# Selective scan on eight cores: four direct pairs instead of eight, end states copied by GpSimd two pairs at a time

## The chip, the cores and the metric

One Trainium2 chip, all 8 cores, one launch. Each core runs the same program on its own share. The metric is device microseconds of the slowest core. Layer 0 is computed by every core for one whole image (two images, four cores each); the later layers are split further.

## What is computed

Four layers. Only the selective scan of layer 0 matters here (batch, direction k of 4, 256 channels d, 16 states n, 4096 tokens l):

```
xs    = [x, x_t, flip(x), flip(x_t)]              # rows, columns, and both reversed
dts, Bs, Cs = split(x_proj_w @ xs)                # 8 + 16 + 16 rows
delta = softplus(dt_w @ dts + dt_b)
h[l]  = exp(delta[l] * A) * h[l-1] + (delta[l] * xs[l]) * B[l]     # A: [256, 16]
y[l]  = sum_n h[l] * C[l]  +  D * xs[l]
```

The four directions' y are added at their places; layer norm, a gate and a projection follow. `x` here is the output `xc` of a 3x3 depthwise convolution with silu.

## The kernel before, in words

`conv_branch` makes `xc` (128 partitions x 2 halves x 64 x 64) in 8 chunks of 512 tokens. VectorE adds five of the nine taps (L459), ScalarE applies silu (L529).

`selective_scan` then runs T = 32 steps t, a direction k = t // 8 and a chunk of 512 tokens each. A step has 16 pairs n. A pair is four channel groups' worth of (32 channels x 4 states = 128 partitions) twice, f = 0 and 1, so two scans of 128x512 on VectorE (`tensor_tensor_scan`, L1027), one after the other. Every scan needs two streams:

- the decay exp(delta * A), which ScalarE makes from `d_rep` (delta, replicated over states by DMA) at L936, into a ring of four buffers, two in PSUM (`ps_da`) and two in SBUF (`da_sb`);
- the inflow u * B. Odd pairs are "turned": ScalarE scales token-major rows of u by B into `ub_tok` (L884, sixteen 128x256 instructions for a group of four pairs), and TensorE transposes them into `ps_inflow` (L716, 8 transposes a pair). Even pairs are "direct": an elementwise product of `u_rep` (an alias of `xt`) and `b_rep`, 128x1024, written into the pair's own h buffer (L640). Five of the eight direct pairs are made by GpSimd (`POOL_N`), four pairs ahead of its other work, and three (n = 0, 8, 12) by VectorE, just ahead of the scan before.

After a pair's scans ScalarE copies its end state (128x2) into `state` (`save`, L895; the scan of the same pair one step later starts from it). GpSimd waits for that copy and multiplies the pair's h by C in place (L1057, 128x1024). TensorE sums over the states into `ps_y` (L733), LAG = 3 pairs behind, and that releases one of HR = 8 h buffers. At the start of a step TensorE puts the old y into `ps_y` (L728), after ScalarE has put the last step's `ps_y` away (`put_y`, L900, in pair PUT = 3 of the next step).

Beside this, each step prepares the next: TensorE projects `xc` (L656, read from SBUF, with a stride in directions 1 and 3), transposes B rows (L664), expands dt (L676) and transposes u (L689); ScalarE does relu (L805), abs (L811), exp (L817), log (L825), square (L833) and copies (L839, L846, L789, L796); VectorE joins delta and makes u (L977 to L994, after pairs 2 and 7). All of it passes through one PSUM bank `ps_p` and one bank `ps_u`.

Nothing reorders instructions: each engine works through its own program in the order of the code, and only semaphores join them. SyncE's queue holds the DMAs of a step in this order: rows of B and C to DRAM, B of half 0, C of groups 0 and 1, then for each quarter q four copies of delta and four of u, B of half 1, C of groups 2 and 3; each is preceded by the waits for its buffer.

At the start of the scan y is set to D * x: VectorE L965 and L968 with TensorE L742 between, chunk by chunk.

Of the kernel before, what the change touches and what calls it, by code (L numbers as in the profile page):

```python
# [41 lines left out]
HALF = PAIRS // 2  # L42
KINDS = 2
POOL_N = (2, 4, 6, 10, 14)
DVE_PAIRS = HALF - len(POOL_N)
POOL_LEAD = 4
NEXT = 8
HR = 8
RING = 4
LAG = 3  # L50
PUT = 3
# [299 lines left out]
def conv_branch(nc, b, xt, cm, wa, gscale, gshift, xc, chosen, operators):  # L351
# [3 lines left out]
    with ExitStack() as ctx:  # L355
# [13 lines left out]
        half_done = p.sem("half_done")  # L369
        S4, K, ALLM = chosen.S4, chosen.K, chosen.ALLM  # L370
# [12 lines left out]
        with nc.Block() as block:  # L383
            @block.sync
            def _(sp):
# [10 lines left out]
                sp.wait_ge(m_stored, 32)  # L396

# [115 lines left out]
            def _(act):  # L513
# [17 lines left out]

                put(0)
# [7 lines left out]
def selective_scan(nc, b, cm, wa, xproj, xd, dtw, xc, y, staged, xt, x_cm, dtw_all):  # L540
# [6 lines left out]
    with ExitStack() as ctx:  # L547
# [11 lines left out]
        ub = [p.sb(f"ub_tok{s}", [P, TILES, BLOCKS, QN * DB]) for s in range(2)]  # L559
# [3 lines left out]
        b_rep = p.sb("b_rep", [P, 2, CH])  # L563
        h = [p.sb(f"h{s}", [P, 2, CH]) for s in range(HR)]
# [4 lines left out]
        ps_r = [p.ps(f"ps_inflow{f}", [P, CH]) for f in range(2)]  # L569
        da = [p.ps(f"ps_da{f}", [P, CH]) for f in range(2)] + [p.sb(f"da_sb{f}", [P, CH]) for f in range(2)]  # L570
        names = """a_clamped d_ready a_exp a_ready y_started xd_ready rows_ready bt_turned bt_copied dt_ready
            abs_ready relu_ready e_ready ln_ready sq_ready far_ready near_ready log_ready delta_ready u_ready u_turned
            u_tok_ready turned rows_stored da_ready dbx_ready pool_dbx_ready
            scanned state_saved hc_ready y_summed y_added x_loaded high_turned dtw_loaded joined""".split()
        (a_clamped, d_ready, a_exp, a_ready, y_started, xd_ready, rows_ready, bt_turned, bt_copied, dt_ready,
         abs_ready, relu_ready, e_ready, ln_ready, sq_ready, far_ready, near_ready, log_ready, delta_ready, u_ready, u_turned,
         u_tok_ready, turned, rows_stored, da_ready, dbx_ready, pool_dbx_ready,
         scanned, state_saved, hc_ready, y_summed, y_added, x_loaded, high_turned, dtw_loaded, joined) = (p.sem(name) for name in names)
        ub_ready = [p.sem(f"ub_ready{s}") for s in range(2)]
# [3 lines left out]
        b_loaded = [p.sem(f"b_loaded{g}") for g in range(2)]  # L583
# [18 lines left out]
        def place_of(n):  # L602

            return n // HALF, n % HALF // KINDS

        def group_of(n):

            return KINDS * (n // HALF) + n % KINDS

        def is_turned(n):  # L610
            return n % KINDS == 1

        def turned_before(t, n):

            return t * HALF + n // KINDS

        def dve_before(t, n):

            return t * DVE_PAIRS + sum(not is_turned(i) and i not in POOL_N for i in range(n))

        def pool_before(t, n):

            return t * len(POOL_N) + sum(i in POOL_N for i in range(n))

        def wait_direct(eng, t, n):

            if dve_before(t, n + 1):
                eng.wait_ge(dbx_ready, dve_before(t, n + 1))
            if pool_before(t, n + 1):
                eng.wait_ge(pool_dbx_ready, pool_before(t, n + 1))  # L630

        def scale_direct(eng, t, n):

            hf, q = place_of(n)
            x = t * PAIRS + n
            if x >= HR:
                eng.wait_ge(y_summed, 2 * (x - HR) + 2)
            eng.wait_ge(u_loaded[q], 16 * QN * (t + 1))
            eng.wait_ge(b_loaded[hf], 16 * (t + 1))
            return eng.tensor_tensor(h[x % HR][:, :, :], u_rep[:, q], halves(b_rep[:, hf, :], 2), ALU.mult)  # L640
# [5 lines left out]
        with nc.Block() as block:  # L646
            @block.tensor
            def _(pe):
                def project(t):

                    if t == 2:
                        pe.wait_ge(bt_copied, 2)
                    elif t:
                        pe.wait_ge(u_tok_ready, 2 * max(1, t - 1))
                    for half in range(2):
                        mm = pe.matmul(ps_u[0:XD, :], xproj[:, t // CB, half, :], piece(xc, t, half),  # L656
                                       start=(half == 0), stop=(half == 1))
                    mm.then_inc(xd_ready, 1)
# [33 lines left out]
                def prepare(n, t):  # L692
                    if n == 4 and t + 1 < T:
                        expand_dt(t + 1, 1)
                    if n == 10 and t + 2 < T:
                        expand_dt(t + 2, 0)
                    if n in (9, 11) and t + 1 < T:
                        turn_u(t + 1, (9, 11).index(n))
                    if n == 13 and t + 3 < T:
                        project(t + 3)  # L700
                    if n == 15 and t + 3 < T:
                        turn_b(t + 3)

                def turn(t, n):
# [3 lines left out]
                    hf, q = place_of(n)  # L708
                    if q == 0:
                        pe.wait_ge(ub_ready[hf], t + 1)  # L710
                    for f in range(2):
                        x = t * PAIRS + n
                        if x >= KINDS:
                            pe.wait_ge(scanned, 2 * (x - KINDS) + f + 1)
                        for i in range(TILES):
                            mm = pe.transpose(ps_r[f][:, i * P:(i + 1) * P], ub[hf][:, i, f * QUADS + q, :], identity)  # L716
                        mm.then_inc(turned, 1)

                def add_y(t, n):

                    x = t * PAIRS + n
                    if n == 0:
                        if t:
                            pe.wait_ge(y_added, t)
                        else:
                            pe.wait_ge(y_started, 1 + CB)
                        for half in range(2):
                            pe.matmul(ps_y[:, half, :], identity, piece(y, t, half), start=True, stop=False)  # L728
                    pe.wait_ge(hc_ready, x + 1)
                    hf, q = place_of(n)  # L730
                    for f in range(2):
                        part = (q + QUADS // 2 * f) % QUADS
                        pe.matmul(ps_y[part * DB:(part + 1) * DB, f, :], cm("sum4"), h[x % HR][:, f, :],  # L733
                                  start=False, stop=(n >= PAIRS - KINDS * QUADS + KINDS * q + 1)).then_inc(y_summed, 1)

                def turn_high(c):

                    if c >= 2:
                        pe.wait_ge(y_started, c)
                    part = xc[:, 1, c * ROWS:(c + 1) * ROWS, :]  # L740
                    for lo, hi in ((0, P // 2), (P // 2, P)):
                        mm = pe.matmul(ps_y[lo:hi, c % 2, :], identity[:, P // 2 - lo:P - lo], part, start=True, stop=True)  # L742
                    mm.then_inc(high_turned, 1)

                for c in range(CB):
                    turn_high(c)
# [27 lines left out]
            def _(act):  # L774
# [16 lines left out]
                def copy_b(t):  # L791

                    act.wait_ge(bt_turned, t + 1)
                    if t >= 3:
                        act.wait_ge(ub_ready[1], t - 2)
# [45 lines left out]
                def copy_u(t, part):  # L841

                    act.wait_ge(u_turned, 2 * t + part + 1)
                    if t:
                        act.wait_ge(ub_ready[1], t)
# [3 lines left out]
                def prepare(n, t):  # L849
                    if n == 0 and 0 < t < T - 2:  # L850
                        copy_b(t + 2)
                    if n == 1 and t + 1 < T:
                        log_dt(t + 1, 0)
                        square_dt(t + 1, 0)
                    if n in (4, 9) and t + 1 < T:
                        copy_delta(t + 1, (4, 9).index(n))
                    if n == 5 and t + 1 < T:
                        relu_dt(t + 1, 1)
                        abs_dt(t + 1, 1)
                    if n == 6 and t + 1 < T:  # L860
                        exp_dt(t + 1, 1)
                        log_dt(t + 1, 1)
                    if n == 7 and t + 1 < T:
                        square_dt(t + 1, 1)
                    if n == 11 and t + 2 < T:
                        relu_dt(t + 2, 0)
                        abs_dt(t + 2, 0)
                    if n == 13 and t + 2 < T:
# [2016 lines left out]
```

## Time and profile before

| what | value |
|---|---|
| median of three runs | 3130.12 us (3125.85 to 3202.1) |
| the profiled execution's own time | 3122.62 us |
| span of its slowest core | 3120.8 us |
| spans of the eight cores | 3094.6 to 3120.8 us |
| busy in the span | PE 76%, VectorE 80%, ScalarE 72%, GpSimd 65% |
| granted TensorE clock | 0.863 to 0.871 of full speed |

A row of the profile names a line of the kernel, the engine, the output and inputs with their shapes, a count, the busy time, the mean time of one, and the engine's idle time just before such instructions with what ended it. Time outside the span is 1.8 us, so the span is nearly the whole of the time.

### The profile page before, as it was taken

The numbers are of one execution on the slowest core, as the hardware profiler recorded it, in microseconds if no ns is written. First come the engines' busy times: TensorE is split into PE (matmuls) and PEld (weight loads), VectorE is DVE, ScalarE is ACT, GpSimd is POOL, SyncE is SP. The second block draws the span as 40 slices with busy tenths as digits, with TensorE's granted clock in tenths as the row PEclk, the third lists the DMA queues.
The fourth block names the chain that finished last, engine by engine and source line by source line (L and its number), as shares of the span: only waits on it lengthen the run. The fifth ranks groups of instructions, "written<-read, shape, count | busy, mean of one in ns | idle before, by whom it ended". The sixth has DMA issues, their size and how long they took to land. (4 is left out here: it accounts for less than half of the span.)

```text
span 3120.8 us, 42511 instructions; the slowest of 8 cores (3094.6 to 3120.8 us)
## 1 busy us (share of the span) xinstructions
PE 2376.4 (76%) x13857; PEld 1218.6 (39%) x13857; DVE 2490.0 (80%) x2828; ACT 2248.4 (72%) x4231; POOL 2014.3 (65%) x937
## 2 busy tenths in 40 slices
PE   6667767768777767777776666776999999977766
PEld 3222222222222222222222222343799999943223
DVE  6778999999999999899999996774566666568883
ACT  2278787878888887888877775366466776659993
POOL 3269999999999999999999887000466555400001
PEclk9777887888888887888888878998999999989997
DMA  6053444535344443535344342003344444100000
GB/s 201 38 125 93 112 114 97 123 81 131 95 116 110 103 120 90 129 86 128 98 112 111 79 115 58 18 1 81 90 83 86 86 86 86 35 13 1 1 1 7
DMA packets 145021, 260.56 MB, mean 83 GB/s; under 512 B 22664, under 2 KB 81688, under 8 KB 143264
## 3 DMA queue, kind: packets, MB, share of 16 engines
q1 hardware_dynamic: 144800, 257.85, 34.8%
q8 instruction: 110, 1.80, 0.3%
q14 instruction: 111, 0.91, 0.1%
HBM read 112.40 MB, written 11.14 MB: 40 GB/s over the span
## 5 line engine op out<-in xcount | busy, mean ns | idle before, releaser
L1057 POOL TENSOR_TENSOR h<-h,c_rep 128x1024 f32<-128x1024 f32 x512 | 1200.4, 2370 | 105.6 <-ACT state L895 105.4
L1027 DVE TENSOR_TENSOR_SCAN h<-da_sb,state,ps_inflow 128x512 f32<-128x512 f32 x448 | 546.1, 1259 | 59.3 <-issue 32.3
L733 PE MATMUL ps_y<-h,common_sb 128*32 128x512 f32 x2048 | 576.0, 737 | 17.2 <-POOL h L1057 17.2
L1027 DVE TENSOR_TENSOR_SCAN h<-ps_da,state,h 128x512 f32<-128x512 f32 x448 | 547.0, 1262 | 40.4 <-issue 34.4
L716 PE MATMUL ps_inflow<-common_sb,ub_tok 128*128 128x128 f32 x2048 | 378.6, 328 | 260.5 <-DVE h L1027 259.4
L640 POOL TENSOR_TENSOR h<-xt,b_rep 128x1024 f32<-128x1024 f32 x160 | 461.7, 2885 | 69.5 <-DMA xt<-poly 67.4
L716 PEld LDWEIGHTS ps_inflow<-common_sb,ub_tok 128*128 128x128 f32 x2048 | 267.5, 165 | 566.4 <-DVE h L1027 305.4
L2044 DVE TENSOR_TENSOR z_lo<-s_ps_z,z_hi 128x512 fp32r<-128x512 f32 x512 | 318.0, 684 | 196.0 <-ACT z_hi L2015 196.0
L884 ACT ACTIVATE ub_tok<-u_rows,b_tok 128x256 f32<-128x256 f32 x1024 | 452.1, 497 | 3.9 <-ACT u_rows L846 0.4
L2015 ACT ACTIVATE z_hi<-s_ps_z 128x512 fp32r<-128x512 f32 x512 | 265.0, 604 | 156.5 <-PE s_ps_z L1960 156.5
L2052 POOL TENSOR_TENSOR x_lo<-x_in,x_hi 128x512 fp32r<-128x512 f32 x32 | 41.2, 1287 | 464.7 <-ACT x_hi L2000 464.7
L895 ACT ACTIVATE state<-h 128x2 f32<-128x2 f32 x512 | 102.6, 200 | 328.8 <-DVE h L1027 327.6
L936 ACT ACTIVATE da_sb<-d_rep,neg_a 128x512 f32<-128x512 f32 x512 | 338.6, 710 | 0.0
L936 ACT ACTIVATE ps_da<-d_rep,neg_a 128x512 f32<-128x512 f32 x512 | 330.7, 680 | 0.0
L1981 PE MATMUL s_ps_o<-z_hi,m_hi 128*128 128x256 f32 x1024 | 303.2, 296 | 0.2 <-DVE z_lo L2044 0.2
L1982 PE MATMUL s_ps_o<-z_lo,m_hi 128*128 128x256 f32 x1024 | 289.8, 283 | 0.0
L1983 PE MATMUL s_ps_o<-z_hi,m_lo 128*128 128x256 f32 x1024 | 289.1, 282 | 0.0
L2620 POOL TENSOR_TENSOR gpart<-glate 128x256 f32<-128x256 f32 x8 | 5.8, 725 | 398.1 <-ACT glate L2575 397.7
L2269 ACT ACTIVATE th<-th 128x4096 f32<-128x4096 f32 (+3 forms) x80 | 235.9, 3022 | 7.5 <-DVE th L2324 7.5
L2324 DVE TENSOR_SCALAR th<-g_rep,f_bias 128x1024 f32<-128x1024 f32 (+7 forms) x320 | 188.6, 655 | 41.9 <-PE ps_s L2303 41.5
L640 DVE TENSOR_TENSOR h<-xt,b_rep 128x1024 f32<-128x1024 f32 x96 | 200.0, 2083 | 7.6 <-DMA xt<-poly 7.6
L1981 PEld LDWEIGHTS s_ps_o<-z_hi,m_hi 128*128 128x128 f32 x1024 | 195.5, 191 | 17.2 <-DVE z_lo L2044 0.4
(354 smaller groups left out, 4042.1 us busy)
## 6 DMA issues: line engine op xcount, KB each, us to landing
d_rep<-delta SPq DMA_DIRECT2D x512, 128.0 KB, 3.1
xt<-poly SPq DMA_DIRECT2D x512, 128.0 KB, 3.0
c_rep<-staged_bc SPq DMA_DIRECT2D x128, 256.0 KB
phi_in<-phi_table SPq DMA_DIRECT2D x128, 256.0 KB, 6.0
b_rep<-staged_bc SPq DMA_DIRECT2D x64, 256.0 KB
x_in<-x_rows SPq DMA_DIRECT2D x128, 64.0 KB, 5.9
xt<-in_x_cm_dram SPq DMA_DIRECT2D x8, 512.0 KB, 7.9
m_plus<-in_m_plus_dram SPq DMA_DIRECT2D x4, 1024.0 KB, 6.1
```

Source lines behind the costliest of these rows:

```text
L640: return eng.tensor_tensor(h[x % HR][:, :, :], u_rep[:, q], halves(b_rep[:, hf, :], 2), ALU.mult)
L716: mm = pe.transpose(ps_r[f][:, i * P:(i + 1) * P], ub[hf][:, i, f * QUADS + q, :], identity)
L733: pe.matmul(ps_y[part * DB:(part + 1) * DB, f, :], cm("sum4"), h[x % HR][:, f, :], start=False, stop=(n >= PAIRS - KINDS * QUADS + KINDS * ...
L884: ins = act.activation(ub[hf][:, i, :, part * DB:(part + 1) * DB], u_tok[:, i, :].rearrange("p (g c) -> p g c", c=DB), ACT.Copy, scale=b_t ...
L936: act.activation(da[v % RING][:, :], d_rep[:, q, f, :], ACT.Exp, scale=neg_a[:, t // CB, f, n:n + 1]).then_inc(da_ready, 1)
L1027: dve.tensor_tensor_scan(h[x % HR][:, f, order], da[v % RING][:, order], inflow, start, ALU.mult, ALU.add).then_inc(scanned, 1)
L1057: pool.tensor_tensor(h[x % HR][:, :, :], h[x % HR][:, :, :], halves(c_rep[:, g, :], 2), ALU.mult).then_inc(hc_ready, 1)
L1981: pe.matmul(out, hi, z, start=(kh == 0 and k == 0 and kind == 0), stop=False)
L1982: pe.matmul(out, hi, rest, start=False, stop=False)
L1983: mm = pe.matmul(out, lo, z, start=False, stop=(kh == 1 and k == KH - 1 and kind == 1))
L2015: act.activation(columns_of(z_hi, c, tile).bitcast(R32), bank(c, tile), ACT.Copy).then_inc(z_rounded, 1)
L2044: dve.tensor_tensor(columns_of(z_lo, c, tile).bitcast(R32), bank(c, tile), columns_of(z_hi, c, tile), ALU.subtract).then_inc(z_split, 1)
```

## The change

Pairs are renumbered by two tables, and only group 0 is direct:

```
-HALF = PAIRS // 2
-KINDS = 2
-POOL_N = (2, 4, 6, 10, 14)
+GROUP = (0, 1, 1, 1, 0, 1, 2, 2, 0, 2, 2, 3, 0, 3, 3, 3)
+QUAD = (0, 0, 1, 2, 1, 3, 0, 1, 2, 2, 3, 0, 3, 1, 2, 3)
+DIRECT_N = (0, 4, 8, 12)
 POOL_LEAD = 4
-HR = 8
-RING = 4
-LAG = 3
-PUT = 3
+HR = 6
+LAG = 4
+PUT = 5
```

Buffers: three `ub_tok` instead of two; `b_rep` for one group instead of two; two `direct` buffers, so that a direct inflow no longer lies in h; six h buffers in one tile; the decay of a turned pair goes to one of four `da_sb` (SBUF), that of a direct pair to `ps_even`, a pair of PSUM banks that also takes the inflow of even turned pairs; odd pairs' inflow goes to `ps_odd`.

```
+def decay(t, n, f):
+    return da_sb[turned_before(t, n) % 2 * 2 + f] if is_turned(n) else ps_even[f]
+def inflow_bank(n, f):
+    return (ps_odd if n % 2 else ps_even)[f]
```

ScalarE no longer saves states, and `scale_turned` has three groups a step (group 2 in pairs 0 to 4, group 3 in 5 to 9, group 1 of the next step in 11 to 15):

```
-                        if x:
-                            save(x - 1)
-                        if n < NEXT:
-                            scale_turned(t, 1, part_of(QN * TILES, n, NEXT))
-                        elif n >= NEXT + 2 and t + 1 < T:
...
-                            scale_turned(t + 1, 0, part_of(QN * TILES, n - NEXT - 2, PAIRS - NEXT - 2))
+                        if n < 10:
+                            scale_turned(t, 2 + n // 5, part_of(QN * TILES, n % 5, 5))
+                        elif n >= 11 and t + 1 < T:
...
+                            scale_turned(t + 1, 1, part_of(QN * TILES, n - 11, 5))
```

GpSimd makes all direct inflows, and copies the end states:

```
+                def scale_direct(t, n):
+                    x, v = t * PAIRS + n, direct_before(t, n)
+                    q = QUAD[n]
+                    if v >= 2:
+                        pool.wait_ge(scanned, 2 * (x - 2 * PAIRS // len(DIRECT_N)) + 2)
+                    pool.wait_ge(u_loaded[q], 16 * QN * (t + 1))
+                    pool.wait_ge(b_loaded, 16 * (t + 1))
+                    pool.tensor_tensor(direct[v % 2][:, :, :], u_rep[:, q], halves(b_rep[:, :], 2), ALU.mult).then_inc(dbx_ready, 1)
...
+                        if n % 2 == 0:
+                            pool.wait_ge(scanned, 2 * (x + 1) + 2)
+                            pool.tensor_copy(state[:, :, n:n + 2],
+                                             h_all[:, x % HR:x % HR + 2, :, last].rearrange("p s f -> p f s")).then_inc(state_saved, 1)
...
-                        pool.wait_ge(state_saved, x + 1)
+                        pool.wait_ge(state_saved, x // 2 + 1)
                         pool.tensor_tensor(h[x % HR][:, :, :], h[x % HR][:, :, :], halves(c_rep[:, g, :], 2),
                                            ALU.mult).then_inc(hc_ready, 1)
```

`xc` no longer stays in SBUF through the scan. The convolution stores it to DRAM in row order (eight stores of 512 KB, and the block of the convolution ends only when they have landed) and, through ScalarE copies into the memory of y, in column order (one store of 4 MB). The scan loads contiguous chunks of 512 KB, one for u (`xw`) and one for the projection (`xp`), each once a step:

```
+                    act.dma_start(xc_maps[0][:, :, c * CH:(c + 1) * CH],
+                                  xc[:, :, c * ROWS:(c + 1) * ROWS, :].rearrange("p f h w -> p f (h w)")).then_inc(rows_kept, 16)
+                    act.activation(xc_cols[:, :, :, c * ROWS:(c + 1) * ROWS].rearrange("p f w h -> p f h w"),
+                                   xc[:, :, c * ROWS:(c + 1) * ROWS, :], ACT.Copy).then_inc(cols_ready, 1)
```

The first setting of y to D * x goes: a diagonal `skip` (three 128-column instructions on VectorE) is TensorE's stationary operand in the first eight steps, with `xw` as the moving one, in place of the identity and y. The work that prepares the next step moves later by one pair in most cases (expand dt in pairs 5 and 11, u in 10 and 12, projection in 14, B rows in 0). SyncE's order becomes: rows, C of group 1, all of u, B, `xw`, all of delta, `xp`, C of groups 0, 2 and 3.

## Rows read from the trace of the kernel before

**Rows 1.** The page's first part: busy time of each engine in the span.

```profile
PE 2376.4 (76%) x13857; PEld 1218.6 (39%) x13857; DVE 2490.0 (80%) x2828; ACT 2248.4 (72%) x4231; POOL 2014.3 (65%) x937
```

**Rows 2.** Windows view: stretch, length, busy PE, PEld, DVE, ACT, POOL, clock, DMA, GB/s.

```profile
312.00:1560.00 1248.00, 911.80 (x3496) 324.33 (x3496) 1153.92 (x1035) 1015.73 (x2231) 1186.26 (x484) 0.82 0.45 108
```

**Rows 3.** Line L900, in the windows 312 to 624 and 1248 to 1560 us.

```profile
L900 ACT ACTIVATE y_b<-ps_y x6: 1005/1007/1008, 350.0 to 621.7; 128x1024 f32<-128x1024 f32 x6
...
L900 ACT ACTIVATE y_b<-ps_y x6: 1005/1006/1917, 1272.6 to 1544.3; 128x1024 f32<-128x1024 f32 x6
```

**Rows 4.** Groups of instructions by line and form, 312 to 1560 us.

```profile
L1057 POOL TENSOR_TENSOR h<-h,c_rep 128x1024 f32<-128x1024 f32 x368 | 861.4, 2366 | 59.8 <-ACT state L895 59.6
L733 PE MATMUL ps_y<-h,common_sb 128*32 128x512 f32 x1472 | 417.4, 741 | 5.5 <-POOL h L1057 5.5
...
L1027 DVE TENSOR_TENSOR_SCAN h<-da_sb,state,ps_inflow 128x512 f32<-128x512 f32 x320 | 390.1, 1259 | 43.5 <-issue 26.5 <-ACT da_sb L936 17.0
L640 POOL TENSOR_TENSOR h<-xt,b_rep 128x1024 f32<-128x1024 f32 x116 | 339.4, 2926 | 1.9 <-ACT state L895 1.7 <-issue 0.2
L884 ACT ACTIVATE ub_tok<-u_rows,b_tok 128x256 f32<-128x256 f32 x736 | 325.3, 497 | 2.9 <-ACT u_rows L846 0.4
L716 PE MATMUL ps_inflow<-common_sb,ub_tok 128*128 128x128 f32 x1472 | 268.0, 325 | 164.8 <-DVE h L1027 163.9
...
L640 DVE TENSOR_TENSOR h<-xt,b_rep 128x1024 f32<-128x1024 f32 x69 | 130.5, 1891 | 0.0
L895 ACT ACTIVATE state<-h 128x2 f32<-128x2 f32 x368 | 73.7, 200 | 216.0 <-DVE h L1027 215.6
...
L728 PE MATMUL ps_y<-y_b,common_sb 128*128 128x512 f32 x92 | 70.8, 905 | 77.6 <-ACT y_b L900 77.6
```

**Rows 5.** GpSimd in order of time: start, length, instruction.

```profile
1006.42 2.35 POOL L640 TENSOR_TENSOR h<-xt,b_rep 128x1024 f32<-128x1024 f32 x1
1008.73 9.34 POOL L1057 TENSOR_TENSOR h<-h,c_rep 128x1024 f32<-128x1024 f32 x4
1018.00 3.37 POOL L640 TENSOR_TENSOR h<-xt,b_rep 128x1024 f32<-128x1024 f32 x1
```

**Rows 6.** VectorE in order of time.

```profile
1016.61 2.56 DVE L640 TENSOR_TENSOR h<-xt,b_rep 128x1024 f32<-128x1024 f32 x1
```

**Rows 7.** ScalarE in order of time.

```profile
1002.84 1.91 ACT L900 ACTIVATE y_b<-ps_y 128x1024 f32<-128x1024 f32 x1
...
1008.53 0.21 ACT L895 ACTIVATE state<-h 128x2 f32<-128x2 f32 x1 [1.92 <-DVE h L1027]
1008.64 0.89 ACT L884 ACTIVATE ub_tok<-u_rows,b_tok 128x256 f32<-128x256 f32 x2
...
1012.04 0.67 ACT L805 ACTIVATE relu<-ps_p,wa_sb 128x512 f32<-128x512 f32 x1
```

**Rows 8.** TensorE in order of time.

```profile
1004.80 3.68 PE L728 MATMUL ps_y<-y_b,common_sb 128*128 128x512 f32 x4 [3.39 <-ACT y_b L900]
...
1010.12 1.09 PE L676 MATMUL ps_p<-xd_rows,dt_w 8*128 8x512 f32 x2
1011.14 1.09 PE L716 MATMUL ps_inflow<-common_sb,ub_tok 128*128 128x128 f32 x8
...
1030.12 1.97 PE L716 MATMUL ps_inflow<-common_sb,ub_tok 128*128 128x128 f32 x8
```

**Rows 9.** GpSimd's groups over the whole span, the short ones.

```profile
L2621 POOL TENSOR_TENSOR gpart<-gpart 128x128 f32<-128x128 f32 x8 | 3.6, 456 | 0.6
...
L2877 POOL MEMSET const-float32-1.0<- 128x1 f32 x1 | 0.1, 100 | 0.0
```

**Rows 10.** Start of the scan: ScalarE in order of time.

```profile
126.99 1.28 ACT L775 ACT_TABLE_LOAD   x1 [2.19 <-PEq L383]
```

**Rows 11.** The same: TensorE.

```profile
139.42 1.88 PE L656 MATMUL ps_u<-xc_b,xproj_sb 128*40 128x512 f32 x4
```

**Rows 12.** The page's sixth part: DMA issues, KB each, us from issue to landing.

```profile
xt<-in_x_cm_dram SPq DMA_DIRECT2D x8, 512.0 KB, 7.9
```

More of the change, by code:

```diff
@@ L558, in selective_scan @@
         u_tok = p.sb("u_rows", [P, TILES, 2 * P])
-        ub = [p.sb(f"ub_tok{s}", [P, TILES, BLOCKS, QN * DB]) for s in range(2)]
+        ub = [None] + [p.sb(f"ub_tok{g}", [P, TILES, BLOCKS, QN * DB]) for g in range(1, NG)]
+        xw = [p.sb(f"xc_weigh{s}", [P, 2, CH]) for s in range(2)]
+        xp = p.sb("xc_project", [P, 2, CH])
+        skip = p.sb("skip_diag", [P, 2, P])
         d_rep = p.sb("d_rep", [P, QUADS, 2, CH])
@@ L562, in selective_scan @@
         c_rep = p.sb("c_rep", [P, NG, CH])
-        b_rep = p.sb("b_rep", [P, 2, CH])
-        h = [p.sb(f"h{s}", [P, 2, CH]) for s in range(HR)]
+        b_rep = p.sb("b_rep", [P, CH])
+        h_all = p.sb("h_all", [P, HR, 2, CH])
+        h = [h_all[:, s] for s in range(HR)]
+        direct = [p.sb(f"direct{s}", [P, 2, CH]) for s in range(2)]
         state = p.sb("state", [P, 2, PAIRS])
@@ L582, in selective_scan @@
         c_loaded = [p.sem(f"c_loaded{g}") for g in range(NG)]
-        b_loaded = [p.sem(f"b_loaded{g}") for g in range(2)]
+        b_loaded = p.sem("b_loaded")
         T = KD * CB
@@ L733, in add_y @@
                         pe.matmul(ps_y[part * DB:(part + 1) * DB, f, :], cm("sum4"), h[x % HR][:, f, :],
[L734 to L746, printed above, removed]
+                                  start=False, stop=(n == last_of(QUAD, q))).then_inc(y_summed, 1)
                 project(0)
@@ L1017, in scan @@
                             dve.wait_ge(turned, 2 * turned_before(t, n) + f + 1)
-                            inflow = ps_r[f][:, order]
+                            inflow = inflow_bank(n, f)[:, order]
                         else:
-                            inflow = h[x % HR][:, f, order]
+                            inflow = direct[direct_before(t, n) % 2][:, f, order]
                         if x >= HR:
@@ L1024, in scan @@
                         if t % CB:
[L1025 removed]
+                            dve.wait_ge(state_saved, (x - PAIRS) // 2 + 1)
                             start = state[:, f, n:n + 1]
[L1027 removed]
+                        dve.tensor_tensor_scan(h[x % HR][:, f, order], decay(t, n, f)[:, order], inflow, start,
                                                ALU.mult, ALU.add).then_inc(scanned, 1)
```

292 lines of the change are left out of this document (156 added, 136 removed).

## The prediction

> **What bounds the kernel now.** I read the page's busy times first: four engines between 65 and 80% of the span, no single bound [rows 1]. The scan fills 178 to 1933 us, more than half of it, so I took a stretch of its inside. The reader is to see there that GpSimd is busy 1186.3 of 1248 us (95%) and VectorE 1153.9 (92%), with ScalarE at 81% and TensorE at 73% [rows 2]. Line L900 runs once a step: 271.7 us over five steps in either window, 54.34 us a step [rows 3]. So the stretch holds 22.97 steps, and a step costs GpSimd 51.6, VectorE 50.2, ScalarE 44.2 and TensorE 39.7 us of 54.34. GpSimd's 2.7 idle us a step are nearly all one wait, for the end state that ScalarE copies (59.8 us in 23 steps), and ScalarE sits 216.0 us waiting to make that copy, for VectorE's scan [rows 4]. GpSimd and VectorE thus take turns as the bound, 2.7 and 4.1 us a step below full.
>
> **VectorE.** The change takes three L640 a step away. They occupied 130.5 us, 5.7 a step [rows 4]. What remains is 44.5 us: 32 scans of 390.1 / 320 = 1.22 us, 39.0 a step [rows 4], and the ten instructions that join delta. VectorE is then the loosest but one.
>
> **GpSimd.** Direct products go from five to four a step. And they get shorter. An L640 takes 2.35 us at 1006.42 but 3.37 at 1018.00; the mean is 2.93 [rows 4, 5]. The difference is VectorE's own L640, issued at 1016.61 and ended at 1019.17: it began while GpSimd was in its four L1057 (to 1018.07) and took 2.56 us, and GpSimd's next product was 1.02 us late [rows 5, 6]. The two shut each other out. After the change VectorE has no instruction with both inputs in SBUF beside GpSimd's: each scan has one input in PSUM and one in SBUF. So I count 20 instructions of 9.34 / 4 = 2.335 us [rows 5] = 46.7 us a step.
>
> Eight copies are added, of four elements a partition, with a wait for their own end before the next product, which a direct product covers in half of the pairs. No row shows such a copy. From below: a memset of one element takes 0.10 us; from above: a 128x128 product, 0.456, and instructions in a chain with their own waits leave 0.6 / 8 = 0.08 us between them [rows 9]. So a copy costs 0.10 to 0.54 with its gap; I take 0.28, nearer the memset, since four elements are nearer to one than to 128. That is 2.2 us a step (0.8 to 4.3). GpSimd: 48.9 us (47.5 to 51.0).
>
> [...]
>
> **ScalarE.** It loses sixteen saves: one starts at 1008.53 and the next instruction at 1008.64, so 0.11 us each, 1.8 a step [rows 7]; more important, it loses the wait in them. It gains sixteen 128x256 scalings (three groups for two). Two take 0.89 us end to end with a mean of 0.497 [rows 4, 7], so each after the first adds 0.40: 6.4 us. 44.2 - 1.8 + 6.4 = 48.8 us, level with GpSimd.
>
> But ScalarE works in order and there is one chain that comes back to it. `put_y` frees `ps_y`; TensorE then loads the old y (or skip times xw), adds pair 0, expands dt into `ps_p`, and only then can relu run. In the trace `put_y` ends at 1004.75, TensorE follows at 1004.80, dt is expanded at 1011.21: 6.5 us [rows 7, 8]. From means: 70.8 / 23 = 3.1 for the loading, 417.4 / 368 = 1.1 for a pair of sums [rows 4], 1.09 for dt [rows 8], and about 0.3 of joints: 5.6. Now this was hidden, since relu (L805, at 1012.04 [rows 7]) came behind ScalarE's waits for scans. After the change ScalarE has between `put_y` (pair 5) and relu (pair 6): six scalings (2.4), a copy of delta (0.5) and one pair's decays (1.2), 4.1 us. It waits 1.5 to 2.4 us; I take 2.0. With 0.6 for its other small waits (DMAs, and unevenness that two pairs of lead don't absorb), ScalarE's round is 48.8 + 2.0 + 0.6 = 51.4 us, and GpSimd's, with 48.9, lies under it.
>
> **TensorE.** Four more turned pairs, 32 transposes: at 268.0 / 1472 = 0.182 us, 5.8 a step [rows 4], so 45.5 us. Eight transposes take 1.09 us at the upper clock level and 1.97 at the lower [rows 8]; the stretch had 0.82 granted [rows 2]. A busier TensorE has less idle ahead of each such burst. It runs in lockstep with the scans: the transposes of pair n+1 wait for the scan of pair n-1, then stand behind the sums of pair n-5, which wait for GpSimd. At 45.5 of 51.4 I add 0.4 us for stalls handed on to VectorE that nobody absorbs.
>
> **Buffers and queues.** Six h buffers instead of eight: GpSimd has six or seven products to do (14.0 to 16.3 us) from the end of the product that frees pair x's buffer to the copy that needs scans x and x+1; sums, transposes and the four scans in between take about 1.1 + 1.1 + 4.9 us. It holds. The copy waits for two pairs instead of one, which costs nothing while GpSimd is behind. On SyncE's queue all of u goes ahead of delta, and u's last quarter waits for direct pair 12, made at GpSimd's pair 8. The next product that needs it is four pairs (9.3 us) later, and decay of pair 0 later still; a quarter of u or delta is 512 KB in four pieces, and 512 KB land in 7.9 us [rows 12]. 512 KB twice, less 256 KB once, is 0.77 MB more than the 5.9 MB of a step now (108 GB/s by 54.34 us), at a DMA share of 0.45 [rows 2]. Cost nothing; if that cover goes, each us of lateness in delta is one us of the step.
>
> **Start.** Silu ends at 124.8 and the scan's block begins at 126.99 [rows 10]; projection starts only at 139.42 [rows 11], behind the setting of y, which goes. In its place come the last 512 KB store, the same 2.2 us of joint, and a 512 KB load; a 512 KB transfer lands in 7.9 us [rows 12]: 124.8 + 7.9 + 2.2 + 7.9 = 142.8, 3.4 us later. The 4 MB store beside it may add a few. The ScalarE copies in the convolution lie in its idle time. I take +3.
>
> **Sum.** 51.4 + 0.4 = 51.8 us a step, 2.5 less than 54.34; by 32 steps 81 us. From the profiled execution's own 3122.6: 3122.6 - 81 + 3 = 3045. That execution lay 7.5 us under the median of the runs (3130.1) and 3.2 under their lowest; I add 4 for a typical run: **3049 us**, 2.6% less.
>
> **Rivals.**
> *Everything is absorbed.* TensorE stays at its upper level, where loading and sums take little over half, the chain fits into ScalarE's 4.1 us, and a step is GpSimd's 48.9 plus 0.6: 49.5. Saves 4.8 by 32 = 155 us: 2975. For it: engines kept waiting today mostly for each other. Against: each step still idles TensorE at `put_y`.
> *The copy is dear or GpSimd is starved.* At 0.54 us a copy and with today's 2.7 idle, GpSimd takes 51.0 + 2.7 = 53.7: saves 0.6 by 32 = 20 us, 3110, within 2%. [...] For it: such waits are what GpSimd has now. Against: the slots waited for VectorE, which loses 5.7 us.
> *ScalarE becomes the bound and slower than today's.* It idled 54.3 - 44.2 = 10.1 us a step. If of that more than 5.5 stay, 48.8 + 5.5 is today's step and beyond is slower. At the lower clock level for the whole chain (3.7 + 2.0 + 2.0 less 4.1 of cover, 3.6), with late u and a wait for `put_y` of 1 us each and transposes at 1.97 a pair making VectorE late by 1.5 more, a step is 56: +1.7 by 32, 3185. Against: the waits were for scans that will now be earlier.
>
> **Chances.** Forecast (50.8 to 52.8 a step) 0.47, absorbed 0.2, dear or starved 0.18, ScalarE slower 0.15. The measurement tells about 2%. The line at 2% faster is 3067, 52.4 a step: all of the absorbed case and four fifths of the forecast, 0.58. Slower by over 2% (3193) is less than the last rival's half with its tail, 0.1. The rest, 0.32, is within 2%. The range, 2970 to 3130, leaves out that rival's most and the lowest tenth.
>
> **What would show it.** Right: L900 every 51 to 52.5 us; GpSimd's L640 all at 2.35 us; a copy at 0.1 to 0.46; no VectorE L640; ScalarE busy some 95% of the stretch, its longest idle in front of relu. Wrong: GpSimd above 97% busy (copy dearer), or idle before its copies for scans that waited for decays (ScalarE bound) or for transposes (TensorE), or ScalarE idle for delta from the DMA.

## The result and the profile after

The changed kernel takes 3197.7 us (median of four runs), against 3136.5 us before: 1.0202 times as long, with a 95% interval of 1.0172 to 1.0232. The kernel is slower; whether by more than 2% the interval leaves open. I had forecast 3049 us. In some executions one die is granted a lower clock and takes longer: ratios compare executions without that, and where a profile has it, its rows are of a core of the other die.

The page, its slowest core and first part:

```profile
span 3203.3 us, 44683 instructions; the slowest of 8 cores (3176.3 to 3203.3 us)
...
PE 2440.2 (76%) x14849; PEld 1321.4 (41%) x14849; DVE 2286.5 (71%) x2726; ACT 2416.0 (75%) x4239; POOL 1893.1 (59%) x1161
```

The same stretch of the scan as in [rows 2], with the same columns, and the put of y, once a step as in [rows 3]:

```profile
312.00:1560.00 1248.00, 910.20 (x4040) 377.65 (x4040) 985.06 (x924) 1075.69 (x2133) 1050.38 (x617) 0.83 0.50 117
```

```profile
L904 ACT ACTIVATE y_b<-ps_y x22: 1005/1015/1923, 318.3 to 1510.3; 128x1024 f32<-128x1024 f32 x22
```

Twenty-one intervals take 1192.0 us, 56.76 us a step, where it was 54.34 [rows 3]. The stretch holds 21.99 steps, so a step costs GpSimd 47.8 us, VectorE 44.8, ScalarE 48.9 and TensorE 41.4. No engine is over 87% busy. The reader is to see that every engine does less than the step lasts by nearly 8 us or more: the work came out near the forecast, the waits did not.

Groups of the same stretch (those that answer to [rows 4]; saves are now L1056 and the direct products L1047):

```profile
L1063 POOL TENSOR_TENSOR h_all<-h_all,c_rep 128x1024 f32<-128x1024 f32 x352 | 824.2, 2364 | 55.1 <-DMA c_rep<-staged_bc 42.3
L893 ACT ACTIVATE ub_tok<-u_rows,b_tok 128x256 f32<-128x256 f32 x1056 | 454.6, 499 | 2.5
...
L1047 POOL TENSOR_TENSOR direct<-xt,b_rep 128x1024 f32<-128x1024 f32 x89 | 210.0, 2359 | 47.6 <-DMA b_rep<-staged_bc 38.7 <-DVE h_all L1025 8.5 <-POOL state L1056 0.4
...
L1025 DVE TENSOR_TENSOR_SCAN h_all<-ps_even,state,direct 128x512 f32<-128x512 f32 x158 | 193.4, 1265 | 105.2 <-issue 86.7 <-ACT ps_even L942 16.8 <-PE ps_y L754 1.7
L1025 DVE TENSOR_TENSOR_SCAN h_all<-da_sb,state,ps_even 128x512 f32<-128x512 f32 x158 | 193.0, 1262 | 76.4 <-PE ps_even L733 69.0 <-ACT da_sb L942 5.9
...
L942 ACT ACTIVATE ps_even<-d_rep,neg_a 128x512 f32<-128x512 f32 x176 | 114.0, 681 | 90.3 <-DMA d_rep<-delta 90.3
...
L1056 POOL COPY state<-h_all 128x4 f32<-128x4 f32 x176 | 33.9, 193 | 94.9 <-DVE h_all L1025 94.8
...
L815 ACT ACTIVATE relu<-ps_p,wa_sb 128x512 f32<-128x512 f32 x44 | 29.9, 680 | 50.2 <-PE ps_p L693 50.2
```

The copy for two pairs takes 193 ns. Direct products take 2.36 us each, all of them. New are waits of a size that the kernel before did not have: the decay of a direct pair for `d_rep` (90.3 us, 4.1 a step), the scan of an even turned pair for its transposes (69.0 us in this row, 3.1 a step), relu for the expanded dt (50.2 us, 2.3), GpSimd for B (1.8 a step) and C (1.9), and GpSimd's copies for the scans (4.3). VectorE's largest idle time is none of these by name: 105.2 us before the scans of direct pairs, most of it under "issue". The rows in order of time below show what it is.

**Where delta is late.** SyncE's queue in one step (start, length, instruction):

```profile
1020.13 10.08 SPq L1115 DMA_DIRECT2D xt<-poly  x16
1030.26 0.58 SPq L1076 DMA_DIRECT2D b_rep<-staged_bc  x1
1030.88 0.59 SPq L1096 DMA_DIRECT2D xc_weigh<-staged_xc  x1
1031.57 10.77 SPq L1115 DMA_DIRECT2D d_rep<-delta  x16
```

and ScalarE's first decay of the next step, with the scan that uses it:

```profile
1041.36 1.30 ACT L942 ACTIVATE ps_even<-d_rep,neg_a 128x512 f32<-128x512 f32 x2 [3.38 <-DMA d_rep<-delta]
1042.14 2.46 DVE L1025 TENSOR_TENSOR_SCAN h_all<-ps_even,state,direct 128x512 f32<-128x512 f32 x2 [4.36 <-issue]
```

Sixteen replications of u take 10.08 us, 0.63 us an issue, and begin when u is made; then come B, the 512 KB for the next u, and only then delta, whose first quarter is issued at 1031.57. Its decay starts at 1041.36, after 3.38 us of idling, and the scan of pair 0 follows at 1042.14, after VectorE has idled 4.36 us. The profile names no releaser there, but the scan starts just behind the first of the two decays. In the kernel before, the same queue put delta's first quarter ahead of u and one quarter of u between each two of delta:

```profile
1028.08 2.47 SPq L1087 DMA_DIRECT2D d_rep<-delta  x4
1030.66 2.43 SPq L1087 DMA_DIRECT2D xt<-poly  x4
1033.19 2.44 SPq L1087 DMA_DIRECT2D d_rep<-delta  x4
```

The transfers take longer too. By the two pages, a copy of delta landed 3.1 us after its issue before the change and lands 6.0 us after it now (the second line is the changed kernel's):

```profile
d_rep<-delta SPq DMA_DIRECT2D x512, 128.0 KB, 3.1
d_rep<-delta SPq DMA_DIRECT2D x512, 128.0 KB, 6.0
```

**Where the put of y holds the scans.** ScalarE, TensorE and VectorE at the start of a step:

```profile
999.18 1.91 ACT L904 ACTIVATE y_b<-ps_y 128x1024 f32<-128x1024 f32 x1
...
1008.01 0.69 ACT L815 ACTIVATE relu<-ps_p,wa_sb 128x512 f32<-128x512 f32 x1 [2.95 <-PE ps_p L693]
```

```profile
1001.14 3.78 PE L748 MATMUL ps_y<-y_b,common_sb 128*128 128x512 f32 x4 [4.51 <-ACT y_b L904]
1004.85 1.92 PE L754 MATMUL ps_y<-h_all,common_sb 128*32 128x512 f32 x4
1006.70 1.28 PE L693 MATMUL ps_p<-xd_rows,dt_w 8*128 8x512 f32 x2
1007.91 1.09 PE L733 MATMUL ps_even<-common_sb,ub_tok 128*128 128x128 f32 x8
```

```profile
1008.66 2.45 DVE L1025 TENSOR_TENSOR_SCAN h_all<-da_sb,state,ps_even 128x512 f32<-128x512 f32 x2 [4.58 <-PE ps_even L733]
```

After the put (999.18 to 1001.09) TensorE loads the old y (3.78 us), sums pair 0, expands dt and only then transposes pair 6. VectorE has idled 4.58 us before that pair's scan at 1008.66, and ScalarE 2.95 before relu at 1008.01.

**The start.** TensorE's first projection:

```profile
147.96 3.63 PE L673 MATMUL ps_u<-xc_weigh,xproj_sb 128*40 128x512 f32 x4 [27.84 <-DMA xc_weigh<-staged_xc]
```

It was at 139.42 [rows 11]. The load it waits for is issued at 130.90, just behind the 4 MB store of the column map on ScalarE's queue, and takes 17.3 us to land.

### The profile page after: what moved, and what is told of

Same layout as the page of the kernel before. It is cut to its first block and busy times, and to the rows that moved or that the text cites. A ratio compares the mean times of both kernels' runs of the same rounds, so it can differ in the third digit from the quotient of the medians.

```text
span 3203.3 us, 44683 instructions; the slowest of 8 cores (3176.3 to 3203.3 us)
## 1 busy us (share of the span) xinstructions
PE 2440.2 (76%) x14849; PEld 1321.4 (41%) x14849; DVE 2286.5 (71%) x2726; ACT 2416.0 (75%) x4239; POOL 1893.1 (59%) x1161
## 5 line engine op out<-in xcount | busy, mean ns | idle before, releaser
L1063 POOL TENSOR_TENSOR h_all<-h_all,c_rep 128x1024 f32<-128x1024 f32 x512 | 1199.1, 2364 | 72.3 <-DMA c_rep<-staged_bc 53.5
L893 ACT ACTIVATE ub_tok<-u_rows,b_tok 128x256 f32<-128x256 f32 x1536 | 661.0, 499 | 3.6
L754 PE MATMUL ps_y<-h_all,common_sb 128*32 128x512 f32 x2048 | 539.1, 693 | 80.3 <-POOL h_all L1063 80.1
L1025 DVE TENSOR_TENSOR_SCAN h_all<-da_sb,state,ps_odd 128x512 f32<-128x512 f32 x448 | 546.5, 1261 | 60.8 <-ACT da_sb L942 44.0
L733 PE MATMUL ps_odd<-common_sb,ub_tok 128*128 128x128 f32 x2048 | 338.2, 304 | 131.9 <-DVE h_all L1025 129.7
L1047 POOL TENSOR_TENSOR direct<-xt,b_rep 128x1024 f32<-128x1024 f32 x128 | 301.9, 2359 | 157.4 <-DMA b_rep<-staged_bc 145.0
L1025 DVE TENSOR_TENSOR_SCAN h_all<-ps_even,state,direct 128x512 f32<-128x512 f32 x224 | 274.2, 1265 | 157.7 <-issue 120.0
L733 PEld LDWEIGHTS ps_odd<-common_sb,ub_tok 128*128 128x128 f32 x2048 | 246.4, 154 | 335.4 <-DVE h_all L1025 269.2
L1025 DVE TENSOR_TENSOR_SCAN h_all<-da_sb,state,ps_even 128x512 f32<-128x512 f32 x224 | 273.6, 1262 | 111.3 <-PE ps_even L733 101.4
L733 PE MATMUL ps_even<-common_sb,ub_tok 128*128 128x128 f32 x1024 | 182.0, 316 | 69.7 <-DVE h_all L1025 66.9
```

The source lines that it names most:

```text
L733: mm = pe.transpose(inflow_bank(n, f)[:, i * P:(i + 1) * P], ub[g][:, i, f * QUADS + q, :], identity)
L893: ins = act.activation(ub[g][:, i, :, part * DB:(part + 1) * DB], u_tok[:, i, :].rearrange("p (g c) -> p g c", c=DB), ACT.Copy, scale=b_to ...
L1025: dve.tensor_tensor_scan(h[x % HR][:, f, order], decay(t, n, f)[:, order], inflow, start, ALU.mult, ALU.add).then_inc(scanned, 1)
L1047: pool.tensor_tensor(direct[v % 2][:, :, :], u_rep[:, q], halves(b_rep[:, :], 2), ALU.mult).then_inc(dbx_ready, 1)
L1063: pool.tensor_tensor(h[x % HR][:, :, :], h[x % HR][:, :, :], halves(c_rep[:, g, :], 2), ALU.mult).then_inc(hc_ready, 1)
```

## The experiments

Each ratio is to the kernel before on the same chip, with its 95% interval. First the queue, the put and one part alone.

**Load for the next u earlier.**

```
+                    if t + 1 < T and t:
+                        load_weigh(t + 1)
                     for q in range(QUADS):
...
-                    if t + 1 < T and t:
-                        load_weigh(t + 1)
```

> The changed kernel with one move on SyncE's queue: the 512 KB load for the next u goes ahead of u's sixteen replications, into time in which the queue waits anyway. Theory Q (delta arrives late because the queue and the DMA engines are full of other things first): one issue of 0.6 us and the transfer of 512 KB leave the path of delta, ScalarE's wait for d_rep (4.1 us a step now) falls by 0.6 to 3 us, and the time by 20 to 60 us, to 3135 to 3175. Theory P (the chain from the put of y to the transposes of pair 6 sets the step): the wait for d_rep falls and comes back elsewhere; under 15 us gained.

Measured: 1.0071 (1.0039 to 1.0102), some 3156 us; a step of 55.5 us, the wait for `d_rep` 68.1 us instead of 90.3. One issue moved, and its 512 KB out of delta's way, is worth 41 us (1.0202 to 1.0071): theory Q. The queue's 0.6 us in 32 steps would be 19 us, an estimate; a copy of delta now lands in 3.7 us, against 6.0, so the transfer ahead of it counts as well as the issue:

```profile
d_rep<-delta SPq DMA_DIRECT2D x512, 128.0 KB, 3.7
```

**Delta between u.**

```
+                    for what in ("d0", "u0", "b", "u1", "d1", "d2", "d3", "u2", "u3"):
```

(in place of all of u, then B, then all of delta; each with its waits, and the load for the next u ahead of them all as in the run above)

> The changed kernel with the queue in the order: load for the next u, then delta 0, u 0, B, u 1, delta 1, 2, 3, u 2, 3. Nothing is added or left out. Theory Q: decay of pair 0 no longer waits for sixteen issues of u (10.1 us), ScalarE's wait of 4.1 us a step goes nearly wholly and GpSimd's for b_rep (1.8 us) with it; 3.5 to 5 us a step, 110 to 160 us, so 3040 to 3090, faster than the kernel before the change. Theory P: only what lies beside the put of y is shared, 1 us a step at most: 3165 or more.

Measured: 1.0031 (1.0012 to 1.0049), 3142.5 us, 54.9 us a step. ScalarE no longer waits for `d_rep`, as theory Q had it, but only 54 us came of a forecast 110 to 160, and GpSimd's wait for B stayed (36.6 us). Its waits:

```profile
DVE h_all L1025 <- PE ps_even L733: 84.0, 32, 5.0
...
DVE h_all L1025 <- ACT da_sb L942: 71.7, 51, 4.8
...
ACT relu L815 <- PE ps_p L693: 55.8, 23, 3.1
...
ACT poly L843 <- DMA xt<-poly: 41.9, 22, 4.1
...
DVE h_all L1025 <- issue: 15.0, 20, 0.8
```

VectorE's unnamed wait before direct pairs is gone (15.0 us, where it was 96.9). The put's chain stands (84.0 and 55.8 us), and a new one has come: square may not overwrite u until its last quarter is read out, and that is now last on the queue.

**Transposes of pair 6 ahead of the loading of y.**

```
                         if n + LEAD < PAIRS:
-                            turn(t, n + LEAD)
+                            if n != PUT:
+                                turn(t, n + LEAD)
+                            if n == PUT - 1:
+                                turn(t, n + LEAD + 1)
```

> The changed kernel with one move on TensorE: the transposes of pair 6 are issued ahead of the loading of y into ps_y and the sums of pair 0, instead of behind them and behind the expansion of dt. Theory P: VectorE's wait for ps_even before pair 6 (3.5 us a step now) goes; 2 to 3.5 us a step, 60 to 110 us: 3090 to 3140. Theory Q: the scans run ahead earlier in the step and then wait longer for the decay of pair 0, since delta's chain on the queue starts at the making of u (pair 8): u too is made earlier, so part of the gain stays, 20 to 60 us. A third theory, that GpSimd's copy for two pairs at once sets the step: no gain.

Measured: 1.0341 (1.0311 to 1.0371), 3237 us: slower than the change itself, and none of the three theories said so. Its waits:

```profile
ACT relu L818 <- PE ps_p L693: 84.0, 22, 4.4
DVE h_all L1028 <- PE ps_y L754: 80.4, 23, 4.3
```

The wait for the transposes became one for the sum of pair 0, whose h buffer pair 6 takes (ring of six), and relu's grew from 50.2 to 84.0 us, since the transposes of pair 6 wait for the scan of pair 4, and y is now loaded behind them.

**The copies alone, in the kernel before.** ScalarE's saves go, GpSimd copies two pairs at a time, h in one tile of eight.

```
-                        if x:
-                            save(x - 1)
...
+                        if n % 2 == 0:
+                            pool.wait_ge(scanned, 2 * (x + 1) + 2)
+                            pool.tensor_copy(state[:, :, n:n + 2],
+                                             h_all[:, x % HR:x % HR + 2, :, last].rearrange("p s f -> p f s")).then_inc(state_saved, 1)
```

> The kernel before with one part of the change alone: GpSimd copies the end states of two pairs in one instruction, ScalarE none; eight h buffers in one tile; all else as before. My theory: the copy costs GpSimd 8 x 0.3 us = 2.4 us a step, where GpSimd was busy 51.6 of 54.3 us, and takes away its waits for ScalarE's copy (2.6 us a step): within 1% of before, 3110 to 3160. The rival, that waiting for the second scan of the pair starves GpSimd: some 2.4 us at each point where it had caught up with VectorE, once or twice a step: 3190 to 3260. The other side: ScalarE, freed of its waits, hands the gain on to VectorE: 3060 to 3100.

Measured: 1.0351 (1.0306 to 1.0397): the rival. GpSimd's waits, and what it holds up:

```profile
POOL state L1053 <- DVE h_all L1025: 116.2, 67, 4.4
...
DVE h_all L641 <- PE ps_y L734: 46.2, 10, 4.9
...
DVE h_all L1025 <- POOL state L1053: 34.4, 11, 3.9
```

```profile
1016.37 1.33 DVE L641 TENSOR_TENSOR h_all<-xt,b_rep 128x1024 f32<-128x1024 f32 x1
1016.54 1.20 POOL L1053 COPY state<-h_all 128x4 f32<-128x4 f32 x1
```

116.2 us of waiting for the second scan (5.4 a step of 58.4) come on top of the work of an engine that was 95% busy; and a copy that meets VectorE's own direct product takes 1.20 us instead of 0.20, as products shut each other out in [rows 5, 6]. The run does not part the copy from the wait for the second scan: the edit brings both.

**The converse in the changed kernel.** The version with delta between u, with ScalarE's saves back and GpSimd's copies gone.

```
+                        if x:
+                            save(x - 1)
...
-                        if n % 2 == 0:
-                            pool.wait_ge(scanned, 2 * (x + 1) + 2)
...
-                        pool.wait_ge(state_saved, x // 2 + 1)
+                        pool.wait_ge(state_saved, x + 1)
```

> The version with delta between u (3142.5 us), with the end states saved again one pair at a time by ScalarE, and GpSimd multiplying a pair as soon as its own state is saved; the rest is left. Theory C (the copy for two pairs on GpSimd starves it and so costs time here as it did in the kernel before): faster, 3090 to 3130. Theory N (the copy is cheap and its wait is covered here; ScalarE, tied to each scan again and busier, is worse): 3150 to 3220.

Measured: 3261 us, in the one execution that can be compared, against 3142.5 with the copies. Theory N by its sign, though beyond its range: the copies are worth some 120 us here, where GpSimd was 87% busy and ScalarE the engine with the most to do, though they cost 110 in the kernel before. How much of it is ScalarE's work and how much the later put behind its waits is not parted.

**Put one pair earlier.**

```
-PUT = 5
+PUT = 4
```

on the version with delta between u:

> The version with delta between u (3142.5 us), and PUT = 4 in place of 5: ScalarE empties ps_y one pair earlier, ahead of the decays of pair 5. Theory R (the put of y, the loading of y and the sum of pair 0 stand in front of pair 6, which needs pair 0's buffer in a ring of six, 3.8 us a step): 1 to 3 us a step less, 3050 to 3110. The rival, that GpSimd's last product of the step before comes too late for an earlier put: ScalarE waits for it instead, and the time stays within 15 us or rises.

Measured: 0.9717 (0.9594 to 0.9841), 52.3 us a step. On the change itself:

> The changed kernel (ratio 1.0202 to the one before) with PUT = 4 in place of 5 alone; the queue as in the change. With delta between u, PUT = 4 took 1.0031 to 0.9717, 1.7 us a step twice over. If the put's chain is the larger half of what went wrong, the ratio falls by 0.025 to 0.035, to 0.985 to 0.995, and delta's wait (4.1 us a step) is then the largest one left. If late delta hides it: 1.005 or more.

Measured: 0.9983 (0.996 to 1.0006), 3129 us, 54.3 us a step, between the two readings; the wait for `d_rep` is 93.7 us, the largest of ScalarE's. So the four corners are 1.0202 (neither), 1.0031 (queue), 0.9983 (put) and 0.9717 (both): 0.017 and 0.022 alone, 0.049 together. The last corner's interval is wide, so that they do more together than the sum of both is not shown. VectorE's waits tell the two causes apart. With the put alone:

```profile
DVE h_all L1025 <- issue: 117.1, 39, 6.6
...
DVE h_all L1025 <- PE ps_even L733: 13.9, 13, 2.0
```

The queue takes the unnamed wait before direct pairs from 96.9 to 15.0 us and leaves that for the even transposes (76.9 to 84.0); the put takes the transposes' from 76.9 to 13.9 and leaves the other (117.1). Waits of the version with both:

```profile
DVE h_all L1025 <- ACT da_sb L942: 64.5, 67, 4.1
...
ACT poly L843 <- DMA xt<-poly: 49.9, 24, 3.7
...
DVE h_all L1025 <- PE ps_even L733: 24.3, 32, 1.8
DVE h_all L1025 <- issue: 14.9, 12, 1.8
```

That for the even transposes fell from 84.0 to 24.3 us, and relu's is down to 0.2.

**y loaded late.** The first sum of each quarter begins the accumulation, and the old y is added at pair 6:

```
+                    if n == YLOAD:
                         for half in range(2):
...
-                                  start=False, stop=(n == last_of(QUAD, q))).then_inc(y_summed, 1)
+                                  start=(n == QUAD.index(q)), stop=(n == last_of(QUAD, q))).then_inc(y_summed, 1)
```

> The version with delta between u (3142.5 us), with the loading of y into ps_y (four matmuls, 3.8 us of TensorE at the lower clock level) moved behind pair 6's turn to be summed; the first sum of each quarter begins the accumulation instead. Same work. Theory R: the put's chain is shorter by 2 to 3.8 us; VectorE's wait for ps_even before pair 6 (3.7 us a step) falls to under 1 and ScalarE's wait for relu (2.4) too: 2.5 to 3.5 us a step, 3030 to 3065, faster than the kernel before. The rival, that the step is set by the queue and the rest only by chance: under 25 us gained.

> The changed kernel (3197.7 us) with the late loading of y alone, the queue as in the change. If the put's chain and the late delta lie one behind the other in a step, their costs add, and this gains as much as in the other version, 70 to 110 us: 3090 to 3130. If they overlap (what is won before pair 6 is lost again waiting for delta of pair 0): under 50 us.

> Delta between u and PUT = 4 (0.9717), with the late loading of y as well. If both shorten one chain and that is off the path with either, within 0.007 of 0.9717; if chains of the same length remain: 0.955 to 0.965.

Measured: 0.9954 (0.9915 to 0.9993) with delta between u; 1.0064 (1.0017 to 1.0112) alone; 0.9931 (0.9904 to 0.9958) with the earlier put. The first two take 24 and 43 us away, so the chain counts, but by far less than theory R had it: 24 us is what the rival allowed (under 25), and 43 what the reading that the two chains overlap allowed (under 50). With delta between u, VectorE's wait for the even transposes fell from 84.0 to 27.3 us, and waits for GpSimd's direct products (38.8) and for decays (79.0) stood in its place. Beside PUT = 4 the late loading costs 67 us, which neither reading had, and why is not settled (the granted clock in the stretch was 0.84, against 0.88 with PUT = 4 alone).

**Two variations of the best.** LAG = 3; and "u2", "u3" ahead of "d3".

> Delta between u and PUT = 4 (0.9717), with LAG = 3 in place of 4: TensorE sums a pair three pairs behind, as in the kernel before. If buffers of h (six) are what the scans still wait for, 0.5 to 1 us a step less: 0.955 to 0.967. If GpSimd's product is mostly not there yet three pairs on, TensorE waits for it in front of the transposes: 0.975 to 1.0.

> Delta between u and PUT = 4 (0.9717), with the last two quarters of u ahead of delta's last. ScalarE waits 2.1 us a step for u to be read out before it may write the next squares (L843), and by theory Q that is the queue's 0.63 us an issue: four issues earlier is 2.5 us, so that wait goes to about nil and 1 to 2 us a step are won, 0.94 to 0.96, unless delta's last quarter then comes late for pair 5. If it is not the queue: within 0.005.

Measured: 0.9856 (0.9823 to 0.989) and 0.9834 (0.9785 to 0.9883). With LAG = 3 TensorE waits 190.7 us for GpSimd's products (107.7 with four), as the second reading said. With u earlier the wait of square went, as expected, and one of log (L835) for `d_rep`, 65.1 us, took its place: the quarters change places on one full queue. Both lie above 0.9721, the ratio with a narrow interval that the last experiment gives.

**The ring.** To make room, C is loaded once for one group and used for all, and the skip diagonal is left out, so these kernels do less than the changed one. Six or eight buffers; then eight with the transposes ahead:

> The changed kernel with less memory in use, as a base for the next one: C is loaded once for one group and used for all, its loads in later steps are left out, and the skip diagonal is left out (the identity stands in for it). Ring of six. The loads of C were GpSimd's wait for 1.9 us a step, but it had idle time beside it: 3150 to 3195.

> The same with a ring of eight h buffers in place of six, and nothing else: C of one group once, no skip diagonal. If the ring is what makes pair 6 wait for the put of y: VectorE's wait for y sums falls, but the transposes of pair 6 still stand behind the loading of y on TensorE, so under 30 us less than with six. If more than 60 us are won, the ring was the cause and the order on TensorE only stood beside it.

> The version with C of one group once, no skip diagonal and a ring of eight (3203 us), with the transposes of pair 6 ahead of the loading of y, as in the run with the ring of six (which rose by 40 us). If order and ring hold pair 6 together, VectorE's wait there goes now (3.5 us a step, 50 to 100 us less: 3105 to 3155). If what the late loading of y does to relu and to the sums behind it sets the step: 3190 to 3240.

Measured: 3194 us at best with six; 1.0221 (1.0166 to 1.0277), 3203 at best, with eight; 1.0331 (1.027 to 1.0392) with eight and the transposes ahead. Eight buffers win nothing over six, so the ring is not the cause. Nor are ring and transposes together: 3235 us is the second reading's range. The last one's waits, and one of its scans:

```profile
DVE h_all L1023 <- ACT da_sb L944: 125.9, 85, 4.4
...
ACT relu L817 <- PE ps_p L692: 75.8, 22, 4.4
```

```profile
1030.14 2.45 DVE L1023 TENSOR_TENSOR_SCAN h_all<-da_sb,state,ps_odd 128x512 f32<-128x512 f32 x2 [4.03 <-ACT da_sb L944]
```

The stall is now before pair 7 (at 1030.14), whose decays stand behind relu on ScalarE: put, loading of y, sum, dt, relu, decay. The chain has three ends (transposes, buffer, decay), and of what was tried only an earlier put, at its beginning, removed the stall.

**The store of the column map behind the first loads.**

```
-                act.dma_start(xc_maps[1][:, :, :], xc_cols[:, :, :, :].rearrange("p f w h -> p f (w h)")).then_inc(cols_stored, 16)
...
+                for s in range(2):
+                    act.wait_ge(weigh_loaded[s], 16)
+                act.wait_ge(project_loaded, 16)
+                act.dma_start(xc_maps[1][:, :, :], y[:, :, :, :].rearrange("p f h w -> p f (h w)")).then_inc(cols_stored, 16)
```

> The changed kernel (1.0202) with that store moved alone. If it holds up the first loads (xc_weigh lands 17.3 us after its issue, and TensorE's first projection stands at 147.96 where it stood at 139.42 before): the first scan 8 to 12 us earlier, 3185 to 3190. If the loads are slow by themselves: within 3 us.

Measured: 1.0137 (1.008 to 1.0194), at best 3182.5 us; and the first projection:

```profile
131.84 3.63 PE L672 MATMUL ps_u<-xc_weigh,xproj_sb 128*40 128x512 f32 x4 [16.39 <-DMA xc_weigh<-staged_xc]
```

The load lands in 4.9 us instead of 17.3. The projection is 16.1 us earlier than in the change, but 3.5 of that is not the store's: in this profile the load is issued at 127.45, in the other at 130.90. By the medians of the eight cores the first scan comes at 175.5 us instead of 188.8, 13.2 earlier. In the whole time the gain (1.0202 to 1.0137) lies within the two intervals.

**All three.**

> Delta between u, PUT = 4 (0.9717, interval 0.959 to 0.984), and the 4 MB store of the column map issued behind the landing of the scan's first three loads instead of ahead of them. The first loads then land in about 8 us instead of 17: 8 to 12 us less in all, a ratio of 0.966 to 0.970, and the interval is narrower for more rounds.

Measured: 0.9721 (0.9693 to 0.9749), 3052.9 us: this version beats both kernels, by 2.8% and 4.7%, a little less than expected. Its stretch:

```profile
312.00:1560.00 1248.00, 980.54 (x4364) 406.89 (x4362) 1058.04 (x996) 1157.59 (x2299) 1131.59 (x664) 0.87 0.53 128
```

A step is 52.6 us, ScalarE 93% busy and GpSimd 91%. The moved store shows no gain beside the wide interval of the version without it.

## Why the prediction was wrong

*The work of each engine.* Right to within 3%, but for TensorE: GpSimd 48.9 forecast and 47.8 measured, VectorE 44.5 and 44.8, ScalarE 48.8 and 48.9; the direct product 2.335 and 2.36 without VectorE beside it; the copy 0.28 with its gap, 0.193 without (the next instruction starts 0.34 us after the copy's start, or 0.15 where it is a direct product). TensorE was over-sized, 45.5 for 41.4: its transposes cost 0.168 us, not 0.182, and the projection from contiguous chunks 1.9 us a step, not 2.9 (65.8 / 23 before, 42.0 / 22 after), together 2.3 us of the 4.1. By these floors VectorE was the loosest of the four, not the loosest but one.

*"Buffers and queues ... Cost nothing".* This is the first of two steps that failed. I weighed what a quarter's transfer takes, never the queue's own time: 0.63 us an issue, sixteen of them behind one event. The new order puts u's 10.1 us, B and the load for the next u (1.2 us) between the making of u and delta's first issue; the order before issued delta's first quarter ahead of any of u. The transfer was sized too low as well: a copy of delta lands in 6.0 us, where it took 3.1. What stood at nothing was a wait of 4.1 us a step on ScalarE and 4.4 on VectorE (96.9 / 22, under "issue"). The runs price it at 0.017 of the time alone (1.0202 to 1.0031) and at about 0.027 once the put is mended (0.9983 to 0.9717, the latter with its wide interval). I had written that each us of lateness in delta is one us of the step; the mechanism was named and its term set to nil. Nor is the rate one for one: taking the wait away brought 1.8 us a step (56.8 to 54.9), since others took its place.

*The chain from the put of y.* I found it, with 6.5 us, and charged 2.0 us to ScalarE's relu; that wait measured 2.3. But I followed it to one engine, and that is the second step that failed. On VectorE it stands in front of pair 6, 3.5 us a step (76.9 / 22 for the transposes in `ps_even`), where the sum had 0.4 for all that TensorE hands on. The put had moved from pair 3 to pair 5 while transposes, buffer and decays of pairs 6 and 7 stayed behind it. Moving it back by one pair is worth 0.022 alone, and about 0.031 with the queue mended. Either repair alone brings the kernel to within 0.5% of the one before; only both make it faster.

*GpSimd's slack.* "Costs nothing while GpSimd is behind" came to no test here, since it was not behind: it waited 94.9 us for scans, 4.3 a step, since these were late.

*The start.* +3 forecast; the first scan came at 193.3, 15.2 us later than before (178.1), and 16.0 later by the medians of the eight cores (172.8 and 188.8). "The 4 MB store beside it may add a few" was the missed size: moving the store took 13.2 us of it away.

*The slower rival*, at 3185, lies by the measured 3197.7, and its 15% was too small. It named late u from the queue and transposes that make VectorE late; the transposes came, and in place of u it was delta. But it made ScalarE the bound, which was 86% busy, and counted a wait of 1 us for `put_y`, which did not come: in the stretch ScalarE does not idle before the put. So part of the nearness is luck.

*The number after the repairs.* With both faults mended and the store moved the time is 3052.9 us and a step 52.6, near the forecast 3049 and 51.8. Part of that is luck too: the floors held, but relu's 2.0 us, the largest wait in the sum, is not there (0.2 us in the whole stretch, with the store where it was); square's wait for u to be read out, 2.1 us a step (49.9 / 24), stands in its place.

## What to carry to other kernels

Floors of engines tell what a schedule could reach; what it reaches is told by the loops between engines, and each has to be walked to every engine that it passes, not only to the busiest. A DMA queue is an engine with a time per instruction: count its issues behind the event that starts them, and put first what is awaited first. When a step that empties a shared buffer moves later, look at everything issued behind it. And judge a part of a change only in the kernel it is for: the copies with their wait for a second scan cost 3.5% in one kernel and were worth about as much in the other.

## What the runs showed of the hardware

An issue on SyncE's queue takes 0.63 us (16 in 10.08) for a 128 KB copy within SBUF. A load of 512 KB issued just behind a 4 MB store on another queue lands in 17.3 us, and in 4.9 without it. A GpSimd copy of four elements a partition takes 0.19 us, and took 1.20 where it met VectorE's product of two SBUF inputs. A 128 KB copy within SBUF landed 3.1 us after its issue in one order of the queue and 6.0 in another, 3.7 when a single 512 KB load was moved out from in front of it.
